# A graph layer on TensorE: features instead of mask rows on the partitions of the product

## The chip, the cores and the metric

The kernel runs on one core of one Trainium2 chip. The metric is the time of one execution in device microseconds (us). Three runs of the kernel before took 909.89, 909.89 and 910.0 us; the median is 909.89. The trace comes from one further execution, which took 910.26 us.

## The reference

The layer takes x (8192 nodes x 256 features, f32), adj (8192 x 8192, int32, 0 or 1, mostly 0) and four small weights.

```python
def _L0_gnn_ref(x, adj, W_self, b_self, W_nb, b_nb, W_comb, b_comb):
    mask = (adj > 0).astype(x.dtype)
    deg = jnp.sum(mask, axis=1, keepdims=True)
    agg = mask @ x / jnp.maximum(deg, 1.0)
    self_f = x @ W_self + b_self
    nb_f = agg @ W_nb + b_nb
    combined = jnp.concatenate([self_f, nb_f], axis=-1)
    out = combined @ W_comb + b_comb
    return jax.nn.relu(out)
h = jnp.maximum(_layernorm(x, axis=-1), 0.0)
x = x + _L0_gnn_ref(h, adj, ...)
```

Nearly all of the work is `mask @ x`: 8192 x 8192 by 8192 x 256. adj alone is 268 MB of reads.

## The kernel before

**Algebra.** The small weights are multiplied in the kernel, so that out = x + relu(own + (mask @ z) / deg + c), with own = h @ (W_self W_comb's upper half), z = h @ (W_nb W_comb's lower half), and c a row of constants. `mask @ z` is done by Strassen's method: nodes are split into two halves of 4096 and features into two halves of 128, and seven products M1 to M7 of 4096 x 4096 by 4096 x 128 take the place of eight. Their z operands are sums and differences of blocks of z. Their mask operands O1 to O7 are bytes of the type fp8: the blocks A11 and A22 of the mask as bytes with the sign bit set (129 for a one), A12 and A21 as plain ones, and differences by bitwise XOR of those. z is held as two f16 parts, high and low, so that each row of a z operand has 256 columns, 128 high and 128 low (`t16`).

**Before the products.** 32 iterations j, each on a pair of row tiles (128 rows from each half of the nodes), make h and z: layer norm (VectorE, ScalarE and GpSimd), transposition (`turn`, L559), the projections (`project`, 12 matmuls of 512 columns, L577), their eviction by ScalarE (L464), the sums of z's blocks on GpSimd (`combine`, L404 and L406), and the split into high and low (L470 by ScalarE, L701 by VectorE). own is stored to the output's place in DRAM (`store_own`, on SyncE's queue) and read back later. There are three buffers for these (`kept`, RING = 3). Tables by iteration (FORM_STEPS_S, FORM_STEPS_V, NEXT_STEPS_V, DIFFERENCE_STEPS, NEXT_LOADS) put the first mask operands and loads among the iterations.

**The products.** There are 64 steps, two to each of 32 rounds. A round makes 128 rows of each half of the output; its two steps are the halves of the sum over nodes, 16 tiles of 128 each. In a step the four blocks A22, A11, A12, A21 (1 MB each, 128 x 2048 int32) come in through `stage`, one buffer for each block, on SyncE's queue. VectorE turns A22 and A11 into bytes (`form`, L714), ScalarE A12 and A21 (`form`, L478, a steep sigmoid, into `plain`, two buffers). VectorE makes two XORs of two operands each (L729, L732) and O1 (L735). Then TensorE makes the seven products in the order M4, M3, M5, M2, M6, M7, M1 (L635): the mask tile of 128 x 128 bytes is the stationary operand, the 256 columns of z the moving one, so a result has mask rows on its partitions and features along its columns. In M2, M3, M4 and M5 a 257th column of ones (`set_ones`, GpSimd) yields the degrees.

**The end of a round.** ScalarE copies the low columns out of PSUM, VectorE adds them to the high ones (L745, L763), takes the reciprocal of two degrees per partition (L749, L751), makes Strassen's sums, scales them by the degree's reciprocal, a scalar for each partition, adds own, and adds x (L793 to L818). SyncE stores 256 KB for each round. The last round ends with `finish_last` (L825 to L856).

What orders the work is the program order of each engine, with semaphores between: no scheduler is involved. A product waits for its operand, and at the start of a round for its bank to be emptied; a load of a block waits for the conversion that read its buffer.

## Time and profile before

| | us |
|---|---|
| median of three runs | 909.89 |
| profiled execution | 910.26 |
| its span in the trace | 908.4 |
| TensorE, matmuls | 894.4 busy (98%), 7726 instructions |
| VectorE | 638.1 busy (70%) |
| ScalarE | 379.6 busy (42%) |
| GpSimd | 93.6 busy (10%), all before the products |
| DMA, mean over the span | 344 GB/s of 312.76 MB |

The span is the time from the first to the last instruction of the profiled execution; 1.86 us of its 910.26 lie outside. Engines are named PE (matmuls), PEld (weight loads, beside PE), DVE (VectorE), ACT (ScalarE), POOL (GpSimd) and SPq (SyncE's queue). Matmuls overlap, so the busy time of PE is made of the stretches in which at least one was in progress, and the mean duration of one is longer than the distance from one start to the next. "Idle before" is time in which an engine waited, with what released it. L635 is line 635 of the kernel before; in what follows, line numbers of the changed kernel are its own.

### The profile page before, as it was taken

The numbers are of one execution on the slowest core, as the hardware profiler recorded it, in microseconds if no ns is written. First come the engines' busy times: TensorE is split into PE (matmuls) and PEld (weight loads), VectorE is DVE, ScalarE is ACT, GpSimd is POOL, SyncE is SP. The second block draws the span as 40 slices with busy tenths as digits, with TensorE's granted clock in tenths as the row PEclk, the third lists the DMA queues.
The fourth block names the chain that finished last, engine by engine and source line by source line (L and its number), as shares of the span: only waits on it lengthen the run. The fifth ranks groups of instructions, "written<-read, shape, count | busy, mean of one in ns | idle before, by whom it ended". The sixth has DMA issues, their size and how long they took to land. (4 is left out here: it accounts for less than half of the span.)

```text
span 908.4 us, 18518 instructions
## 1 busy us (share of the span) xinstructions
PE 894.4 (98%) x7726; PEld 755.3 (83%) x7726; DVE 638.1 (70%) x1238; ACT 379.6 (42%) x325; POOL 93.6 (10%) x122
## 2 busy tenths in 40 slices
PE   7999899999999999999999999999999999999997
PEld 5555488888888888888888888888888888888886
DVE  5999866777676666667776676666666677667763
ACT  3999853333333333333333333333333333333320
POOL 3888830000000000000000000000000000000000
PEclk9999999999999999999999999999999999999999
DMA  6586779999999999999999999999999999999940
GB/s 214 174 287 235 267 249 417 398 409 405 377 378 374 377 385 380 382 379 371 366 376 373 365 376 367 379 374 389 374 391 359 380 376 368 375 371 371 372 198 13
DMA packets 61506, 312.76 MB, mean 344 GB/s; under 512 B 6896, under 2 KB 8304, under 8 KB 28656
## 3 DMA queue, kind: packets, MB, share of 16 engines
q1 hardware_dynamic: 60880, 311.06, 87.9%
q8 instruction: 61, 1.00, 0.4%
q10 hardware_dynamic: 544, 0.52, 0.2%
q14 instruction: 21, 0.17, 0.1%
HBM read 294.78 MB, written 16.78 MB: 343 GB/s over the span
## 5 line engine op out<-in xcount | busy, mean ns | idle before, releaser
L635 PE MATMUL banks<-t,operands 128*128 128x257 f16 x7168 | 786.2, 272 | 0.1
L635 PEld LDWEIGHTS banks<-t,operands 128*128 128x128 fp8e4 x7168 | 695.3, 97 | 91.1 <-issue 0.3
L478 ACT ACTIVATE plain<-stage,few 128x2048 uint8<-128x2048 int32 x128 | 256.1, 2002 | 312.7 <-DMA stage<-in_adj_dram 311.4
L714 DVE TENSOR_SCALAR operands<-stage 128x2048 uint8<-128x2048 int32 x128 | 156.6, 1230 | 33.7 <-DMA stage<-in_adj_dram 33.6
L729 DVE TENSOR_TENSOR operands<-plain,operands 128x1024 uint32<-128x1024 uint32 x64 | 78.5, 1226 | 73.2 <-PE banks L635 67.3
L745 DVE TENSOR_TENSOR work<-banks,work 128x512 f32<-128x512 f32 x32 | 22.1, 692 | 134.2 <-ACT work L529 134.2
L577 PE MATMUL banks<-t,xh 128*128 128x512 f16 x384 | 87.6, 379 | 1.0 <-DVE xh L695 1.0
L732 DVE TENSOR_TENSOR operands<-plain,operands 128x1024 uint32<-128x1024 uint32 x64 | 78.2, 1222 | 0.0
L577 PEld LDWEIGHTS banks<-t,xh 128*128 128x128 f16 x384 | 37.5, 98 | 40.1 <-DVE xh L695 1.2
L529 ACT ACTIVATE work<-banks 128x516 f32<-128x516 f32 x32 | 19.2, 600 | 99.8 <-PE banks L635 99.8
L533 ACT ACTIVATE work<-banks 128x256 f32<-128x256 f32 x31 | 11.9, 383 | 82.1 <-PE banks L635 82.1
L735 DVE SCALAR_TENSOR_TENSOR operands<-operands 128x512 uint32<-128x512 uint32 x64 | 44.1, 688 | 0.0
L695 DVE SCALAR_TENSOR_TENSOR xh<-banks,xh 128x512 f16<-128x512 f32 x32 | 21.9, 684 | 5.8 <-ACT xh L455 5.7
L701 DVE TENSOR_TENSOR t<-operands,t 128x896 f16<-128x896 f32 x22 | 24.5, 1115 | 1.7 <-ACT t L470 1.6
L651 DVE BATCH_NORM_STATS2 few<-t 128x6 f32<-128x256 f32 x60 | 21.9, 411 | 4.6 <-DMA t<-in_x_dram 4.6
L464 ACT ACTIVATE operands<-banks 128x1024 f32<-128x1024 f32 x22 | 22.6, 1025 | 5.7 <-PE banks L577 2.8
L559 PEld LDWEIGHTS banks<-ident,t 128*128 128x128 f32 x120 | 14.3, 141 | 12.7 <-ACT t L448 4.7
L406 POOL TENSOR_TENSOR operands<-operands 128x256 f32<-128x256 f32 x22 | 24.6, 1119 | 1.7
L559 PE MATMUL banks<-ident,t 128*128 128x128 f32 x120 | 18.3, 275 | 5.3 <-DVE xh L695 1.8
L470 ACT ACTIVATE t<-operands 128x896 f16<-128x896 f32 x22 | 20.8, 948 | 3.1 <-POOL operands L406 3.1
L448 ACT ACTIVATE t<-t,few 128x256 f32<-128x256 f32 x30 | 17.8, 601 | 10.1 <-DVE few L683 10.1
L772 DVE SCALAR_TENSOR_TENSOR own<-own,c_row 128x512 f32<-128x512 f32 x32 | 21.9, 684 | 0.0
(78 smaller groups left out, 360.1 us busy)
## 6 DMA issues: line engine op xcount, KB each, us to landing
stage<-in_adj_dram SPq DMA_DIRECT2D x256, 1024.0 KB, 9.2
xh<-in_x_dram SPq DMA_DIRECT2D x32, 256.0 KB, 8.6
own<-out_dram SPq DMA_DIRECT2D x32, 256.0 KB, 10.0
out_dram<-xh SPq DMA_DIRECT2D x31, 256.0 KB, 5.7
t<-in_x_dram SPq DMA_DIRECT2D x30, 256.0 KB, 4.6
out_dram<-operands SPq DMA_DIRECT2D x22, 256.0 KB, 2.5
out_dram<-work SPq DMA_DIRECT2D x10, 256.0 KB, 2.2
plain<-in_x_dram SPq DMA_DIRECT2D x2, 256.0 KB, 5.4
```

The lines of the kernel that those rows point to most:

```text
L406: pool.tensor_tensor(z[:, 5:7, :], z[:, 0:4:3, :], z[:, 4:5, :].to_broadcast([P, 2, P]), ALU.add).then_inc(combined, 1)
L464: act.activation(kept[j % RING][:, 0:4 * D].rearrange("p (a t w) -> p t a w", a=2, t=2), pair_ps[j % RING][:, :, :].rearrange("p t (a w) - ...
L478: act.activation(plain[:, i % 2, b - A12, :].bitcast(U8), stage[:, b, :], ACT.Sigmoid, bias=steep, scale=STEEP, saturate=False).then_inc(f ...
L559: mm = pe.transpose(turn_ps[j % 2][:, at:at + P], x_tile(j, t)[:, half * P:(half + 1) * P], ident[:, :])
L577: mm = pe.matmul(pair_ps[j % RING][:, t, :].rearrange("p (a n) -> p a n", a=2), h_t[:, j % RING, i, t, half, :], w12[:, w, half, :].rearra ...
L635: mm = pe.matmul(banks[:, n, 0:width], bytes_of[:, k, :], t16[:, KQ * h + k, SLOT[n], 0:width], start=(h == 0 and k == 0), stop=(h == 1 an ...
L701: dve.tensor_tensor(t16[:, j, :, P:D], kept_z(j), t16[:, j, :, 0:P], ALU.subtract).then_inc(t_low, 1)
L714: dve.tensor_scalar(operand(i, o).bitcast(U8), stage[:, b, :], 0.0, float(MINUS_ONE_BYTE), ALU.is_gt, ALU.mult).then_inc(formed_v, 1)
L729: dve.tensor_tensor(slots[i % 2][:, 0:2, :], plain[:, i % 2, :, :], twice(a11), ALU.bitwise_xor).then_inc(operand_ready, 1)
L732: dve.tensor_tensor(slots[i % 2][:, 2:4, :], plain[:, i % 2, :, :], twice(a22), ALU.bitwise_xor).then_inc(operand_ready, 1)
L735: dve.scalar_tensor_tensor(operand(i, O1), a22, SIGN_OFF, a11, ALU.bitwise_and, ALU.bitwise_xor).then_inc(operand_ready, 1)
L745: dve.tensor_tensor(prod_a[:, :, 0:P], banks[:, M2:M2 + 4, 0:P], prod_a[:, :, 0:P], ALU.add).then_inc(merged_a, 1)
```

## The change

**Products.** z becomes the stationary operand (128 x 128 f16, high and low apart) and the mask bytes the moving one, 512 rows at a time. A result has features on its partitions and 512 mask rows along its columns. High and low are added up in the same PSUM bank. There are 8 rounds of 512 rows of each half, and 8 steps (parts) to a round, each of 4 tiles of nodes; still 64 steps with four blocks of 1 MB.

**Degrees.** They now vary along the columns, and are counted from the mask's bytes: in each step VectorE takes the sign bit off A11 and A22 (bitwise AND, L815) and adds A12 and A21 as 16-bit words (L828); GpSimd adds up the four tiles of the step and the running total in three 32-bit additions (`add_up`, L414, L422, and L425 or L420). Once a round ScalarE converts the totals (L523), TensorE multiplies them with a matrix of ones, two matmuls of 512 columns (`spread_total`, L700), and VectorE holds the results (L837) and takes the reciprocal of 1024 elements (L841).

**Ends of rounds.** ScalarE copies M4 and M3 whole; VectorE takes M5, M2, M6, M7 and M1 from PSUM in eight additions of 512 (L847 to L866) during the round's last step, and in steps 1 and 3 of the next round scales, adds own and adds x. ScalarE applies relu with the constants as its bias. own, x and the result move as 1 MB each, once a round, on ScalarE's queue. x comes in a second time, transposed on the host, and the output is transposed on the host.

**Buffers.** `plain` has one buffer instead of two: ScalarE's conversion of step i waits for VectorE's XORs and addition of step i-1. `prepare(i)` (AND, two XORs, addition, O1) waits for GpSimd's additions of step i-1.

**Before the products.** A projection is 24 matmuls of 256 columns. VectorE makes all of step 0's operands, with everything of steps 0 and 1 in iterations 25 to 31; six adjacency loads stand at iterations 26 to 31. `store_own` writes runs of 512 bytes.

**The end.** The last two steps are reordered: the products M4, M3, M5, M2 of both, then M1, M6, M7 of both, with the two degree matmuls between.

The core of the diff; the finish of the last round, the removed sums of a round, declarations and renamed buffers are left out, lines that are only empty too.

```diff
-HALVES_OF_K = 2
...
-SPAN = KQ * P
+ROUNDS = 8
+PARTS = 8
+STEPS = ROUNDS * PARTS
+K_TILES = 4
+ROWS = 512
+SPAN = K_TILES * ROWS
...
-FORM_STEPS_S = {20: A12, 23: A21}
-FORM_STEPS_V = {19: A22, 21: A11}
-DIFFERENCE_STEPS = {29: 0, 30: 1, 31: 2}
-NEXT_STEPS_V = {25: A22, 28: A11}
+FORM_STEPS_V = {25: A22, 26: A11}
+PLAIN_STEPS_V = {27: A12, 28: A21}
+NEXT_STEPS_V = {29: A22, 30: A11}
+PREPARE_STEP = 31
...
-NEXT_LOADS = {20: (1, A22), 22: (1, A11), 23: (1, A12), 25: (1, A21), 27: (2, A22), 29: (2, A11)}
+NEXT_LOADS = {26: (1, A22), 27: (1, A11), 28: (1, A12), 29: (1, A21), 30: (2, A22), 31: (2, A11)}
+LAST_BASE = 7 * (STEPS - 2)
...
+                at = slice(j % K_TILES * P, (j % K_TILES + 1) * P)
                 sp.wait_ge(evicted, j + 1)
-                sp.dma_start(out[j, :, :], kept[j % RING][:, 0:2 * D]).then_inc(own_stored[j % RING], DONE)
...
+                sp.dma_start(out[j // K_TILES, :, :, at], kept[j % RING][:, 0:2 * D].rearrange("p (b m) -> p b m", b=4)
+                             ).then_inc(own_stored[j % RING], DONE)
...
+            def add_up(i):
+                r, part = divmod(i, PARTS)
+                pool.wait_ge(joined, i + 1)
+                pool.tensor_tensor(counts_4[:, :, 0:2, :], counts_4[:, :, 0:2, :], counts_4[:, :, 2:4, :], ALU.add
+                                  ).then_inc(quartered, 1)
+                pool.wait_ge(quartered, i + 1)
+                if part == 0:
+                    if r > 0:
+                        pool.wait_ge(total_cast, r)
+                    pool.tensor_tensor(total_4, counts_4[:, :, 0, :], counts_4[:, :, 1, :], ALU.add).then_inc(counted, 1)
+                else:
+                    pool.tensor_tensor(counts_4[:, :, 0, :], counts_4[:, :, 0, :], counts_4[:, :, 1, :], ALU.add
+                                      ).then_inc(halved, 1)
+                    pool.wait_ge(halved, i - r)
+                    pool.tensor_tensor(total_4, total_4, counts_4[:, :, 0, :], ALU.add).then_inc(counted, 1)
...
-                if i == 1:
-                    act.wait_ge(h_turned, PAIRS)
-                if i >= 2:
-                    act.wait_ge(operand_ready, 3 * (i - 2) + 2)
-                act.activation(plain[:, i % 2, b - A12, :].bitcast(U8), stage[:, b, :], ACT.Sigmoid, bias=steep, scale=STEEP,
+                act.wait_ge(operand_ready, 3 * (i - 1) + 2)
+                act.wait_ge(joined, i)
+                act.activation(plain[:, b - A12, :].bitcast(U8), stage[:, b, :], ACT.Sigmoid, bias=steep, scale=STEEP,
                                saturate=False).then_inc(formed_s, 1)
...
+            for s in range(STEPS):
+                r, part = divmod(s, PARTS)
+                if part == PARTS - 1 and r < ROUNDS - 1:
+                    copy(r, M4)
+                    copy(r, M3)
+                if s + 2 < STEPS:
+                    form_both(s + 2)
+                if r == 0 and part == 2:
+                    load_own(0)
+                if part == PARTS - 2:
+                    cast_total(r)
+                if part == 2 and r > 0:
+                    load_again(r - 1)
+                    rectify(r - 1, 0)
+                    rectify(r - 1, 1)
+                if part == 4 and r > 0:
+                    store(r - 1)
+                    load_own(r)
+            r = ROUNDS - 1
...
-                        mm = pe.matmul(pair_ps[j % RING][:, t, :].rearrange("p (a n) -> p a n", a=2), h_t[:, j % RING, i, t, half, :],
...
+                        pe.matmul(into[:, 1, t * D:(t + 1) * D], h_t[:, j % RING, i, t, half, :],
+                                  w12[:, w, half, (1 + t) * D:(2 + t) * D], start=(at == 0), stop=(at == len(steps) - 1))
+                for f in range(2):
+                    for at, (half, i, w) in enumerate(steps):
+                        mm = pe.matmul(into[:, 0, f * D:(f + 1) * D].rearrange("p (t m) -> p t m", t=2),
+                                       w12[:, w, half, W_OWN + f * P:W_OWN + (f + 1) * P], h_t[:, j % RING, i, :, half, :],
                                        start=(at == 0), stop=(at == len(steps) - 1))
...
-                                   start=(h == 0 and k == 0), stop=(h == 1 and k == KQ - 1))
+                if r == 0 and n == M4:
+                    pe.wait_ge(t_low, K_TILES * (part + 1))
+                bytes_of = operand(i, OPERAND[n]).bitcast(FP8).rearrange("p (k m) -> p k m", k=K_TILES)
+                for k in range(K_TILES):
+                    for low in range(2):
+                        mm = pe.matmul(banks[:, n, :], t16[:, K_TILES * part + k, SLOT[n], low * P:(low + 1) * P],
+                                       bytes_of[:, k, :], start=(part == 0 and k == 0 and low == 0),
+                                       stop=(part == PARTS - 1 and k == K_TILES - 1 and low == 1))
...
+                pe.matmul(banks[:, SPREAD, :], ones[:, :], total_16[:, t, :], start=True, stop=True).then_inc(spread, 1)
...
+            for s in range(STEPS - 2):
+                r, part = divmod(s, PARTS)
+                for at, n in enumerate(ORDER):
+                    product(r, part, n)
+                    if part == PARTS - 1 and at == 1:
+                        spread_total(r, 0)
+                    if part == 0 and r > 0 and at == 3:
+                        spread_total(r - 1, 1)
+            r = ROUNDS - 1
+            for n in LAST_OUTER:
+                product(r, PARTS - 2, n)
+            for n in LAST_OUTER:
+                product(r, PARTS - 1, n)
+                if n == M3:
+                    spread_total(r, 0)
+            spread_total(r, 1)
+            for n in LAST_INNER:
+                product(r, PARTS - 2, n)
+                product(r, PARTS - 1, n)
...
+            def prepare(i):
...
+                dve.wait_ge(formed_v, 2 * (i + 1))
+                if i >= 1:
+                    dve.wait_ge(counted, i)
                 else:
...
-                dve.tensor_tensor(prod_a[:, :, 0:P], banks[:, M2:M2 + 4, 0:P], prod_a[:, :, 0:P], ALU.add).then_inc(merged_a, 1)
...
-                dve.reciprocal(rdeg, deg_held).then_inc(rdeg_ready, 1)
...
+                    dve.wait_ge(h_turned, PAIRS)
+                dve.tensor_scalar(counts[:, :, :], operands[:, i % 2, PLACE_OF[O3]:PLACE_OF[O3] + 2, :], SIGN_OFF, None,
+                                  ALU.bitwise_and).then_inc(absolute, 1)
+                if i >= 2:
+                    dve.wait_ge(product_done, 7 * (i - 1))
+                if i == 0:
+                    dve.wait_ge(formed_p, 2)
+                else:
+                    dve.wait_ge(formed_s, 2 * i)
+                dve.tensor_tensor(operands[:, i % 2, 0:2, :], plain[:, :, :], twice(a11), ALU.bitwise_xor
+                                  ).then_inc(operand_ready, 1)
+                dve.tensor_tensor(operands[:, i % 2, 2:4, :], plain[:, :, :], twice(a22), ALU.bitwise_xor
+                                  ).then_inc(operand_ready, 1)
+                dve.wait_ge(absolute, i + 1)
+                dve.tensor_tensor(counts_2, counts_2, plain_2, ALU.add).then_inc(joined, 1)
+                dve.scalar_tensor_tensor(operand(i, O1), a22, SIGN_OFF, a11, ALU.bitwise_and, ALU.bitwise_xor
+                                         ).then_inc(operand_ready, 1)
+            def hold_degree(r, t):
+                dve.wait_ge(spread, 2 * r + t + 1)
+                if r > 0:
+                    dve.wait_ge(scaled, 2 * r)
+                dve.tensor_scalar(rdeg[:, t, :], banks[:, SPREAD, :], 1.0, MASK_UNIT, ALU.max, ALU.mult).then_inc(deg_held, 1)
+            def invert(r):
+                dve.wait_ge(deg_held, 2 * (r + 1))
+                dve.reciprocal(rdeg, rdeg).then_inc(rdeg_ready, 1)
...
+                dve.tensor_tensor(work[:, 0:2, :], work[:, 0:2, :], both(1), ALU.mult).then_inc(scaled, 1)
...
+            for s in range(STEPS - 2):
+                r, part = divmod(s, PARTS)
+                base = {n: 7 * s + at + 1 for at, n in enumerate(ORDER)}
+                prepare(s + 1)
+                form(s + 2, A22)
+                form(s + 2, A11)
+                if part == PARTS - 1:
+                    hold_degree(r, 0)
+                    take_outer(r, base)
+                    take_inner(r, base)
+                if part == 0 and r > 0:
+                    hold_degree(r - 1, 1)
+                    invert(r - 1)
+                if part == 1 and r > 0:
+                    add_to_own(r - 1)
+                if part == 3 and r > 0:
+                    add_x(r - 1)
+            prepare(STEPS - 1)
```

VectorE's program, two steps of the kernel before: a round's last sums (L811 to L818), the operands of two steps (L729 to L735), and the conversions (L714); `own` and `xh` are results on their way out.

```order
L714 TENSOR_SCALAR operands<-stage 128x2048
L811 SCALAR_TENSOR_TENSOR own<-banks,few,own 128x128 x2
L815 SCALAR_TENSOR_TENSOR own<-banks,few,own 128x128 x2
L818 SCALAR_TENSOR_TENSOR xh<-own,xh 128x2x128
L729 TENSOR_TENSOR operands<-plain,operands 128x1024
L732 TENSOR_TENSOR operands<-plain,operands 128x1024
L735 SCALAR_TENSOR_TENSOR operands<-operands 128x512
L714 TENSOR_SCALAR operands<-stage 128x2048 x2
L729 TENSOR_TENSOR operands<-plain,operands 128x1024
L732 TENSOR_TENSOR operands<-plain,operands 128x1024
L735 SCALAR_TENSOR_TENSOR operands<-operands 128x512
L772 SCALAR_TENSOR_TENSOR own<-own,c_row 128x512
```

The same engine in the changed kernel, from the last two of a round's eight additions from PSUM through the first step of the next round; `counts` holds the mask counts, `arena` the sums, degrees and own.

```order
L864 TENSOR_TENSOR arena<-banks,arena 128x512
L866 TENSOR_TENSOR arena<-banks,arena 128x512
L815 TENSOR_SCALAR counts<-operands 128x1024
L823 TENSOR_TENSOR operands<-plain,operands 128x1024
L825 TENSOR_TENSOR operands<-plain,operands 128x1024
L828 TENSOR_TENSOR counts<-counts,plain 128x2048
L829 SCALAR_TENSOR_TENSOR operands<-operands 128x512
L794 TENSOR_SCALAR operands<-stage 128x2048 x2
L837 TENSOR_SCALAR arena<-banks 128x512
L841 RECIPROCAL arena<-arena 128x1024
```

A step's operands now take five instructions instead of three, the sums of a round come in one place per eight steps, and the reciprocal of 1024 elements stands behind the second degree matmul's result.

GpSimd in the changed kernel, from the last sums of z on; in the kernel before its program ends there, with memsets of ones.

```order
L385 TENSOR_TENSOR arena<-arena 128x128
L387 TENSOR_TENSOR arena<-arena 128x256
L414 TENSOR_TENSOR counts<-counts 128x2x256
L420 TENSOR_TENSOR total<-counts 128x256
L414 TENSOR_TENSOR counts<-counts 128x2x256
L422 TENSOR_TENSOR counts<-counts 128x2x128
L425 TENSOR_TENSOR total<-total,counts 128x256
```

The first two rows are the last pair's sums of z; then come a round's first step with two additions, and every other step with three, which GpSimd did not have.

VectorE's last instructions in the changed kernel, from the second degree matmul's result on; `stage` there holds x, on its way out.

```order
L837 TENSOR_SCALAR arena<-banks 128x512
L841 RECIPROCAL arena<-arena 128x1024
L964 TENSOR_TENSOR arena<-arena 128x512
L966 TENSOR_TENSOR arena<-arena 128x512
L969 TENSOR_TENSOR arena<-arena 128x512
L971 TENSOR_TENSOR arena<-arena 128x512
L974 TENSOR_TENSOR arena<-banks,arena 128x512
L975 TENSOR_TENSOR arena<-banks,arena 128x512
L978 TENSOR_TENSOR stage<-stage,arena 128x1024
L980 TENSOR_TENSOR arena<-arena 128x512
L982 TENSOR_TENSOR arena<-arena 128x512
L985 TENSOR_TENSOR arena<-banks,arena 128x512
```

Where the kernel before has instructions of 128 elements in `finish_last`, there are now instructions of 512, with eight more behind these (L987 to L1003).

## Rows read from the trace of the kernel before

**Rows 1.** Page, busy us, share of the span and instructions of each engine.
```profile
PE 894.4 (98%) x7726; PEld 755.3 (83%) x7726; DVE 638.1 (70%) x1238; ACT 379.6 (42%) x325; POOL 93.6 (10%) x122
```

**Rows 2.** Groups by line (out<-in, count | busy us, mean ns | idle): the products.
```profile
L635 PE MATMUL banks<-t,operands 128*128 128x257 f16 x7168 | 786.2, 272 | 0.1
L635 PEld LDWEIGHTS banks<-t,operands 128*128 128x128 fp8e4 x7168 | 695.3, 97 | 91.1 <-issue 0.3
```

**Rows 3.** Stretches: us, busy PE, PEld, DVE, ACT, POOL (count); clock, DMA share, GB/s.
```profile
140.00:150.00 10.00, 10.00 (x93) 8.83 (x92) 6.58 (x16) 3.01 (x4) 0.00 (x0) 1.00 1.02 419
600.00:700.00 100.00, 100.00 (x914) 88.46 (x912) 67.65 (x129) 37.41 (x25) 0.00 (x0) 1.00 0.96 374
```

**Rows 4.** Waits of SyncE's queue: waited for, us in total, times, longest us.
```profile
SPq L312 <- DVE operands L714: 397.3, 120, 7.6
```

**Rows 5.** Timeline (start us, us, engine, line), one pair's projection.
```profile
14.29 5.34 PE L577 MATMUL banks<-t,xh 128*128 128x512 f16 x24
```

**Rows 6.** Durations of line 577, ns, smallest/median/largest.
```profile
L577 PEld LDWEIGHTS banks<-t,xh x384: 95/98/98, 14.1 to 116.9; 128*128 128x128 f16 x192
L577 PE MATMUL banks<-t,xh x384: 379/379/389, 14.3 to 117.1; 128*128 128x512 f16 x192
```

**Rows 7.** Stretches before the products, columns as in rows 3.
```profile
52.00:82.00 30.00, 30.00 (x161) 16.24 (x159) 27.66 (x62) 28.33 (x39) 26.83 (x32) 1.00 0.83 299
82.00:117.00 35.00, 32.15 (x164) 16.24 (x162) 30.58 (x44) 31.01 (x42) 29.33 (x31) 1.00 0.69 242
```

**Rows 8.** DMA issues: out<-in, queue, count, KB each, median us to landing.
```profile
out_dram<-operands SPq DMA_DIRECT2D x22, 256.0 KB, 2.5
```

**Rows 9.** Groups by line: mask conversions, XORs, O1, and sums on PSUM.
```profile
L478 ACT ACTIVATE plain<-stage,few 128x2048 uint8<-128x2048 int32 x128 | 256.1, 2002 | 312.7 <-DMA stage<-in_adj_dram 311.4
L714 DVE TENSOR_SCALAR operands<-stage 128x2048 uint8<-128x2048 int32 x128 | 156.6, 1230 | 33.7 <-DMA stage<-in_adj_dram 33.6
L729 DVE TENSOR_TENSOR operands<-plain,operands 128x1024 uint32<-128x1024 uint32 x64 | 78.5, 1226 | 73.2 <-PE banks L635 67.3
L735 DVE SCALAR_TENSOR_TENSOR operands<-operands 128x512 uint32<-128x512 uint32 x64 | 44.1, 688 | 0.0
L745 DVE TENSOR_TENSOR work<-banks,work 128x512 f32<-128x512 f32 x32 | 22.1, 692 | 134.2 <-ACT work L529 134.2
L763 DVE TENSOR_TENSOR work<-banks,work 128x256 f32<-128x256 f32 x31 | 12.9, 416 | 0.0
```

**Rows 10.** Durations of GpSimd's f32 additions, ns, smallest/median/largest.
```profile
L406 POOL TENSOR_TENSOR operands<-operands x22: 726/900/1660, 23.7 to 119.9; 128x256 f32<-128x256 f32 x22
L404 POOL TENSOR_TENSOR operands<-operands x22: 452/463/1398, 23.1 to 118.6; 128x128 f32<-128x128 f32 x22
```

**Rows 11.** Timeline from 107 to 113 us, GpSimd and VectorE.
```profile
107.57 0.88 POOL L404 TENSOR_TENSOR operands<-operands 128x128 f32<-128x128 f32 x1 [1.36 <-ACT operands L464]
...
108.06 1.48 DVE L714 TENSOR_SCALAR operands<-stage 128x2048 uint8<-128x2048 int32 x1
...
111.06 1.47 DVE L729 TENSOR_TENSOR operands<-plain,operands 128x1024 uint32<-128x1024 uint32 x1
...
111.53 1.59 POOL L406 TENSOR_TENSOR operands<-operands 128x256 f32<-128x256 f32 x1
```

**Rows 12.** Durations of two-element instructions, ns, smallest/median/largest.
```profile
L751 DVE RECIPROCAL few<-few x32: 165/167/167, 138.8 to 900.1; 128x2 f32<-128x2 f32 x32
L749 DVE TENSOR_SCALAR few<-few x32: 168/169/170, 138.6 to 899.9; 128x2 f32<-128x2 f32 x32
L746 DVE TENSOR_TENSOR few<-work x32: 150/152/153, 138.4 to 899.7; 128x2 f32<-128x2 f32 x32
```

**Rows 13.** Timeline of the end, TensorE and VectorE.
```profile
871.82 31.83 PE L635 MATMUL banks<-t,operands 128*128 128x257 f16 x289
...
900.96 0.61 DVE L793 SCALAR_TENSOR_TENSOR own<-work,few,own 128x128 f32<-128x128 f32 x2
...
905.96 0.29 DVE L856 SCALAR_TENSOR_TENSOR xh<-own,xh 128x128 f32<-128x128 f32 x1
```

566 lines of the change are left out of this document (255 added, 311 removed).

## The prediction

> **What bounds the kernel now.** I read the busy shares first, then the groups of instructions by line, the stretches, the waits, and the timeline of the last microseconds. TensorE is busy 98% of the span [rows 1]. One line makes up 786.2 us of it: 7168 matmuls with 0.1 us of idle time before them [rows 2]. In a middle stretch TensorE is busy 100 us of 100 and loads 912 stationary tiles, one for each matmul, at a granted clock of 1.00, so one mask product of 256 or 257 columns costs 109.6 ns [rows 3]. VectorE is busy 68 us of the same 100, ScalarE 37. The waits of SyncE's queue show why: its loads wait 397.3 us until VectorE has freed a block [rows 4]. The DMA engines are 0.96 busy there at 374 GB/s; the stretch from 140 to 150 us shows that they can do 419 [rows 3]. So the kernel is bound by how many columns TensorE streams, with VectorE and DMA behind it at a distance that has to be worked out. All sums are against the profiled execution's 910.26 us (span 908.4, 1.86 outside it), 0.37 above the median of the runs.
>
> **The products.** 64 steps x 7 products x 4 k-tiles x 2 (high and low part) make 3584 matmuls of 512 columns, and 16 more spread the degrees: 3600 in place of 7168. A dense run of 24 matmuls of 512 columns lasts 5.34 us [rows 5], the last of them 379 ns [rows 6], so one start follows another by (5.34 - 0.379) / 23 = 0.2157 us. 3600 x 0.2157 = 776.5 us against 786.2: **-9.7 us**. No row shows fp8 bytes as the moving side. Weight loads of fp8 and of f16 take 97 and 98 ns [rows 2, 6], so a narrower element is not read more slowly, and I exclude a loss. From 109.6 to 215.7 ns the cost is 0.415 ns for each further column, the 2.4 GHz level, so there is nothing to gain beyond it either. The weight loads, half as many and each under a 216 ns matmul, stay hidden.
>
> **Before the products.** Each of 32 pairs now has 24 matmuls of 256 columns in place of 12 of 512: 24 x 0.1096 = 2.630 against 12 x 0.2157 = 2.588 us. TensorE is full from 52 to 82 us [rows 7], so this is on the path: 32 x 0.04 = **+1.3 us**. ScalarE loses two mask conversions of 2.0 us here, VectorE gains two of 1.23 [rows 9] and all of step 0's preparation at iteration 31; six adjacency loads stand in a row at iterations 26 to 31, and each store is cut into runs of 512 bytes. A pair takes 3.0 us (161 matmuls, 16 a pair, in 30 us); a block of 1.05 MB and a store of 0.26 MB in that time are 437 GB/s, above the 419 seen. A store has three pairs, 9 us, before its buffer is wanted again, and lands in 2.5 us [rows 8], so I take nothing. The bounds: -2.9 us (the 35 - 32.15 us of idle time between 82 and 117 us vanishes) to +6 us (the stores' slack is used up in the last pairs).
>
> **What has to stay hidden: VectorE and GpSimd.** A step is 56 x 0.2157 = 12.08 us of TensorE. VectorE's part of it by rows [rows 9]: two conversions of 1.230, two XORs of 1.226, the instruction for O1 of 0.688. New are the bitwise AND of 1024 words and the addition of 2048 halfwords. For the AND, a one-source instruction like the conversion (2048 in 1.230), half the length gives 0.70; at XOR's rate it is 1.23; I take 0.70, since that row is the nearest in kind. For the addition, XOR's rate of one element a cycle gives 2.30 (1.226 + 2 x 0.538, the step from 512 to 1024 elements), the conversion's rate 1.23. I take 1.23, which the engine reaches for as many elements in the conversion's row, and keep 2.30. Sum per step: 2.46 + 2.45 + 0.69 + 0.70 + 1.23 = 7.5 us.
> The Trainium skill, "VectorE: DVE Perf Modes", section on the perf-mode tier table, has a two-tensor operation at two elements a cycle when the elements are 16 bits wide, 1224 ns for 2048. By it the addition would be 1.22 us; no run here shows it yet.
> GpSimd's three additions have 512, 256 and 256 words. Its f32 additions take 0.452 us at the least for 128 and 0.726 for 256 [rows 10], 0.274 more for each 128, so 1.27 + 0.73 + 0.73 = 2.7 us; but the longest of the same shape take 1.40 and 1.66. The timeline shows why: VectorE's conversion at 108.06 takes 1.48 in place of 1.23 while a GpSimd addition is in progress, and GpSimd's addition at 111.53 takes 1.59 because it gets going only when the XOR of 111.06 has ended [rows 11]. Each holds the other up for about its length, so I count both in one row: 10.2 us a step of 12.08.
> Each round of 8 steps (8 x 12.08 + 2 x 0.22 = 97.1 us) adds on VectorE ten instructions of 512 elements on PSUM, 0.69 each; four of 1024, 1.23 each; one of 2048, 2.30: 14.1 us, and the reciprocal of 1024. Its row, two elements in 167 ns, lies next to a one-source instruction of the same size, 169 ns, and 15 ns above a two-source one, 152 ns [rows 12]. By the first it costs 0.16 us and a cycle an element, the step of 0.538 us for 512: 1.2 us. By the second it costs 7.5 ns more for each element: 8.9. I take 1.2, the row that it is nearest to, and keep 8.9. Together 8 x 10.2 + 14.1 + 1.2 = 96.9 us; GpSimd's additions in the two steps where VectorE works on PSUM or inverts run beside it, -5.4: **91.5 of 97.1 us**. It stays hidden, with 5.6 us a round to spare. A preparation starts a step before its operand is wanted, so lateness within a round is carried too. Of the new waits, ScalarE's conversions stand behind VectorE's addition of the step before, and behind them the copies of M4 and M3 that free two banks, and SyncE's next loads: XORs, addition and conversions, 2.45 + 1.23 + 2 x 2.0 = 7.7 us, close within 12.08. VectorE's AND waits for GpSimd's 2.7 us, which end long before.
>
> **The end.** Now 4.75 us pass from TensorE's last product (871.82 + 31.83 = 903.65) to the end of the span, of them 2.15 after VectorE's last instruction (905.96 + 0.29) [rows 13]. After the change six products, 48 x 0.2157 = 10.35 us, stand behind the second matmul of the degrees. VectorE has behind it, in order: two takes and the holding of the degree, the reciprocal, eleven instructions of 512 and one of 1024. Consecutive ones overlap by about 0.09 (two of 0.35 in 0.60 or 0.61 us), so 0.60 each: 14 x 0.60 + 1.14 + 1.2 = 10.7 us, 0.4 us after TensorE. Then one wait for ScalarE's Relu of 512 (taken as VectorE's 0.69, with 0.1 for the signals) and an addition of 0.60, six halves of 256 elements (0.416 alone [rows 9], 0.33 in a row: 2.0), a Relu of a half (0.4), and the store as now, 2.15: 6.3 us in place of 4.75: **+1.6**.
> Sum: 910.3 - 9.7 + 1.3 + 1.6 = **903.5 us**. Its own range is 900 (the idle time between 82 and 117 us goes) to 908.
>
> **The rivals.**
> 1. *The reciprocal is slow, and the kernel slower than before.* At 8.9 us the end grows by 7.7, since nothing hides it there: 911.2. In each round the row becomes 91.5 + 7.7 = 99.2 of 97.1 us, and TensorE waits 2.1 us in each of 7 rounds for a bank that VectorE has not emptied: 926. It decides from 6.8 us on (1.2 and the 5.6 to spare), where the rounds overflow; at 8.0 the end alone has used up the gain. For it speak the 15 ns above the two-source row, against it the 2 ns below the one-source row. Chance 0.24, of it 0.10 for a cost at the end alone, if the rounds have more to spare than I count. The Trainium skill, "VectorE: DVE Perf Modes", section on the fixed hardware budget, says that reciprocal is an iterative division with a repeat count of 8. If that means eight cycles an element, 1024 of them would be an estimated 8.5 us; two elements can't show it.
> 2. *VectorE and GpSimd overflow without it*: the halfword addition at 2.30 adds 8.6 us a round, 100.1 of 97.1, 3.0 x 7 = 21 us: 925. Integer additions on GpSimd at half again the f32 time would do as much (8 x 1.35 = 10.8 us). For it: neither form has a row. Against: both assumed rates have one. Chance 0.10.
> 3. *The transfers become the bound.* A round moves 32 blocks of 1.049 MB and 3 MB more: 36.7 MB in 97.1 us, 378 GB/s. If the 374 of the steady stretch were the limit, a round would take 98.1, 8 us more in all: 911.5. For it: the busy share of 0.96. Against: 419 in another stretch, and the 397.3 us in which SyncE's queue waits for VectorE and not the reverse. Chance 0.10.
> 4. *The pairs' stretch is held up* by stores and by VectorE's fuller iterations 25 to 31, near the upper bound: +5 us, 908.5, no change that can be told. Chance 0.08.
>
> **How the numbers follow.** My forecast has 0.48. About 0.2%, 1.8 us, is what a measurement of this kernel can tell from no change: under 908.1 is faster, above 911.7 slower. Faster: the forecast and a third of rivals 3 and 4, 0.54. Same: a third of rivals 3 and 4 each, rounded, and a reciprocal that costs only the end, 0.18. Slower: what is left of rivals 1 to 4, 0.28. The range 898 to 926 reaches to the two overflows as priced; it leaves out what of rivals 1 and 2 costs more than that, and a little below, together 0.15.
>
> **What would show it.** Right: 3584 matmuls in the product line with some 773 us busy and no idle time before them; the halfword addition and the reciprocal near 1.2 us; 6 to 7 us from the last product to the end. Wrong: products that wait for VectorE once a round (slow reciprocal or addition) or a reciprocal of many microseconds; a first product later than 120 us (rival 4); conversions that wait for mask blocks while TensorE waits for VectorE (rival 3).

## The result and the profile after

The changed kernel takes 959.92 us (median of 4 runs, 955.99 to 962.44) against 909.89: slower, with a ratio of 1.0546 (95% interval 1.0508 to 1.0584). The forecast was 903.5 us, with a range of 898 to 926.

The page of the changed kernel, busy shares and the DMA engines' busy tenths in 40 slices; they answer to [rows 1].

```profile
PE 903.7 (94%) x4550; PEld 453.2 (47%) x4550; DVE 744.9 (78%) x799; ACT 373.2 (39%) x303; POOL 342.8 (36%) x283
...
DMA  5694789997899779996999679987999699978931
```

TensorE is no longer full, and no other engine is: VectorE has 78%. The DMA engines, which were steadily at 9 tenths during the products before, fall to 6 or 7 once a round. The costliest groups show what stands around this; they answer to [rows 2, 9, 10, 12].

```profile
L687 PE MATMUL banks<-operands,t 128*128 128x512 fp8e4 x3584 | 792.0, 384 | 4.0 <-DVE arena L848 3.7
L462 ACT ACTIVATE plain<-stage,few 128x2048 uint8<-128x2048 int32 x126 | 246.4, 1996 | 515.4 <-DVE counts L828 459.5
L414 POOL TENSOR_TENSOR counts<-counts 128x512 uint32<-128x512 uint32 x64 | 123.0, 1921 | 545.2 <-DVE counts L828 545.2
L794 DVE TENSOR_SCALAR operands<-stage 128x2048 uint8<-128x2048 int32 x128 | 188.2, 1482 | 161.6 <-DMA stage<-in_adj_dram 160.3
L828 DVE TENSOR_TENSOR counts<-counts,plain 128x2048 uint16<-128x2048 uint16 x64 | 77.9, 1217 | 0.0
...
L841 DVE RECIPROCAL arena<-arena 128x1024 f32<-128x1024 f32 x8 | 52.4, 6553 | 0.3
...
L700 PE MATMUL banks<-arena,ones 128*128 128x512 f16 x16 | 7.1, 443 | 33.0 <-ACT arena L523 33.0
```

ScalarE's conversions, which before waited 311.4 us for mask blocks [rows 9], now wait 459.5 us for VectorE's addition. VectorE's conversions wait 160.3 us for mask blocks (33.6 before, [rows 9]) and have become slower, 1482 ns for 1230 in the mean. The reciprocal takes 6.55 us. The waits of SyncE's queue answer to [rows 4]:

```profile
SPq L314 <- ACT plain L462: 605.9, 124, 12.7
```

Before, its loads waited most of all for VectorE's conversions, 397.3 us and 7.6 at the longest; now they wait 605.9 us for ScalarE's, 12.7 at the longest, and these wait for VectorE's addition. The queue takes the blocks of a step in the order A12, A21, A22, A11, so that a late conversion of ScalarE's A12 holds up all four.

Where the 50.6 us between the two spans are: the first product starts at 114.1 us (117.3 before), -3.2; the products take 831.8 us from there (786.3), +45.5; 13.1 us follow them (4.75), +8.3. In the stretch of the products, 114 to 946 us, TensorE is busy for 794.9 us of 832: it stands still for 37.1 us.

The timeline of VectorE and ScalarE behind a round's last additions from PSUM, in the changed kernel (start us, us, engine, line).

```profile
426.95 0.68 DVE L866 TENSOR_TENSOR arena<-banks,arena 128x512 f32<-128x512 f32 x1
...
430.42 1.22 DVE L828 TENSOR_TENSOR counts<-counts,plain 128x2048 uint16<-128x2048 uint16 x1
...
431.75 3.90 ACT L462 ACTIVATE plain<-stage,few 128x2048 uint8<-128x2048 int32 x2 [13.04 <-DVE counts L828]
432.16 3.96 DVE L794 TENSOR_SCALAR operands<-stage 128x2048 uint8<-128x2048 int32 x2
...
436.75 6.55 DVE L841 RECIPROCAL arena<-arena 128x1024 f32<-128x1024 f32 x1
...
446.03 1.22 DVE L828 TENSOR_TENSOR counts<-counts,plain 128x2048 uint16<-128x2048 uint16 x1
...
447.36 3.89 ACT L462 ACTIVATE plain<-stage,few 128x2048 uint8<-128x2048 int32 x2 [11.71 <-DVE counts L828]
```

The same time in stretches of 4 us (columns as in rows 3).

```profile
430.00:434.00 4.00, 4.00 (x20) 1.77 (x19) 4.00 (x4) 2.25 (x2) 2.21 (x2) 1.00 0.07 27
434.00:438.00 4.00, 4.00 (x20) 1.86 (x19) 3.97 (x4) 1.65 (x1) 2.62 (x2) 1.00 0.78 276
438.00:442.00 4.00, 4.00 (x21) 1.77 (x19) 4.00 (x1) 0.00 (x0) 0.00 (x0) 1.00 1.02 422
...
446.00:450.00 4.00, 4.00 (x21) 1.78 (x19) 4.00 (x5) 2.64 (x2) 2.60 (x2) 1.00 0.00 0
```

ScalarE converts two blocks right behind each addition L828 and then stands still until the next. VectorE converts its own two in the same 4 us. So all four block buffers come free at once; the loads then run at 422 GB/s, fill them, and stop: from 446 to 450 us nothing is loaded, since every buffer waits for VectorE, which was in the reciprocal. TensorE does not feel it here (4.00 of 4.00). It pays at the end of the round, where the missing time has used up its stock of operands: the 33.0 us in the row of the degree matmuls L700 above. These wait for ScalarE's L523, which converts the totals that GpSimd makes behind the same late addition L828.

### The profile page after: what moved, and what is told of

It is laid out like the page before. It is cut to its first block, busy times and chain, and to the rows that moved or that the text cites. A ratio compares the mean times of both kernels' runs of the same rounds, so it can differ in the third digit from the quotient of the medians.

```text
span 959.0 us, 11646 instructions
## 1 busy us (share of the span) xinstructions
PE 903.7 (94%) x4550; PEld 453.2 (47%) x4550; DVE 744.9 (78%) x799; ACT 373.2 (39%) x303; POOL 342.8 (36%) x283
## 4 chain that ended last, share of the span: by engine, by line
DMA 34%; DVE 27%; issue 15%; PE 14%; ACT 5%; POOL 4%; SPq 1%; ACTq 1%; DVEq 0%; POOLq 0%
DMA stage<-in_adj_dram 32%; PE banks L687 13%; DVE operands L794 8%; DVE operands L825 3%; ACT plain L462 3%; DVE counts L828 3%; DVE counts L815 1%; DVE few L731 1%; DVE t L781 1%; SPq L314 1%; DVE arena L876 1%; DMA out_dram<-arena 1%; DVE operands L829 1%; DVE arena L882 1%; DVE arena L837 1%
## 5 line engine op out<-in xcount | busy, mean ns | idle before, releaser
L687 PE MATMUL banks<-operands,t 128*128 128x512 fp8e4 x3584 | 792.0, 384 | 4.0 <-DVE arena L848 3.7
L687 PEld LDWEIGHTS banks<-operands,t 128*128 128x128 f16 x3584 | 354.2, 99 | 438.9 <-issue 25.4
L462 ACT ACTIVATE plain<-stage,few 128x2048 uint8<-128x2048 int32 x126 | 246.4, 1996 | 515.4 <-DVE counts L828 459.5
L414 POOL TENSOR_TENSOR counts<-counts 128x512 uint32<-128x512 uint32 x64 | 123.0, 1921 | 545.2 <-DVE counts L828 545.2
L794 DVE TENSOR_SCALAR operands<-stage 128x2048 uint8<-128x2048 int32 x128 | 188.2, 1482 | 161.6 <-DMA stage<-in_adj_dram 160.3
L828 DVE TENSOR_TENSOR counts<-counts,plain 128x2048 uint16<-128x2048 uint16 x64 | 77.9, 1217 | 0.0
L422 POOL TENSOR_TENSOR counts<-counts 128x256 uint32<-128x256 uint32 x56 | 62.3, 1113 | 4.4
L815 DVE TENSOR_SCALAR counts<-operands 128x1024 uint32<-128x1024 uint32 x64 | 44.2, 691 | 24.5 <-POOL total L425 23.1
L425 POOL TENSOR_TENSOR total<-total,counts 128x256 uint32<-128x256 uint32 x56 | 59.5, 1062 | 4.4
L841 DVE RECIPROCAL arena<-arena 128x1024 f32<-128x1024 f32 x8 | 52.4, 6553 | 0.3
L622 PE MATMUL banks<-t,arena 128*128 128x256 f16 x384 | 47.2, 273 | 1.0 <-DVE arena L775 1.0
L626 PE MATMUL banks<-arena,t 128*128 128x256 f16 x384 | 47.2, 273 | 0.0
L700 PE MATMUL banks<-arena,ones 128*128 128x512 f16 x16 | 7.1, 443 | 33.0 <-ACT arena L523 33.0
L451 ACT ACTIVATE arena<-banks 128x1024 f32<-128x1024 f32 x32 | 32.8, 1024 | 12.4 <-DVE t L781 9.4
```

The lines of the kernel that those rows point to most:

```text
L414: pool.tensor_tensor(counts_4[:, :, 0:2, :], counts_4[:, :, 0:2, :], counts_4[:, :, 2:4, :], ALU.add).then_inc(quartered, 1)
L422: pool.tensor_tensor(counts_4[:, :, 0, :], counts_4[:, :, 0, :], counts_4[:, :, 1, :], ALU.add).then_inc(halved, 1)
L425: pool.tensor_tensor(total_4, total_4, counts_4[:, :, 0, :], ALU.add).then_inc(counted, 1)
L462: act.activation(plain[:, b - A12, :].bitcast(U8), stage[:, b, :], ACT.Sigmoid, bias=steep, scale=STEEP, saturate=False).then_inc(formed_s, 1)
L622: pe.matmul(into[:, 1, t * D:(t + 1) * D], h_t[:, j % RING, i, t, half, :], w12[:, w, half, (1 + t) * D:(2 + t) * D], start=(at == 0), sto ...
L626: mm = pe.matmul(into[:, 0, f * D:(f + 1) * D].rearrange("p (t m) -> p t m", t=2), w12[:, w, half, W_OWN + f * P:W_OWN + (f + 1) * P], h_t ...
```

## The experiments

The medians of the kernel before beside these runs were 909.9 to 910.6 us.

**First four: which part of the chain.** The reciprocal made cheap:

```diff
-                dve.reciprocal(rdeg, rdeg).then_inc(rdeg_ready, 1)
+                dve.tensor_scalar(rdeg, rdeg, 0.5, None, ALU.mult).then_inc(rdeg_ready, 1)
```

> The reciprocal of 1024 is replaced by a multiplication of as many (so the sums are not divided by the degree). Three theories. Ring: each mask block has one buffer, so load, conversion and VectorE's preparation follow each other in a ring of about 10.5 us a step; what VectorE does besides in the last step of a round and the first two of the next is added to it, the loads stand still meanwhile and cannot make it up. Sum: VectorE, held up by GpSimd, is simply full, and only its total counts. Place: TensorE's in-order program stands still at the degree matmuls (33 us and half clock after them), whatever VectorE does. Ring: 5.9 us less (6.55 to about 0.7) in 7 rounds and at the end, of it some 4 a round late in the ring: 960 - 7 x 4 - 6 = 926, 915 to 930. Sum: 960 - 8 x 5.9 = 913. Place: only the end gains, 954.

Measured 926.2 us. The ring theory holds; Sum (913) and Place (954) miss. That its 926 is met to the number is partly luck, as "some 4 a round" was a guess.

VectorE's work of a round's end spread over the round (the core of the edit; ScalarE's relu, its load of x and its store move with it):

```diff
-                    invert(r - 1)
-                if part == 1 and r > 0:
-                    add_to_own(r - 1)
-                if part == 3 and r > 0:
+                if part in (1, 2) and r > 0:
+                    invert(r - 1, part - 1)
+                if part == 3 and r > 0:
+                    scale(r - 1)
+                if part == 4 and r > 0:
+                    add_to_own(r - 1)
+                if part == 5 and r > 0:
```

> The same VectorE work, spread over a round: the reciprocal in two halves in steps 1 and 2, scaling in step 3, adding own in step 4, x in step 5 (were 0, 1, 1, 3). Ring: no step has more than about 3.3 us besides the preparation but the last of a round (5.5), so the loads hardly stop: 960 - 40 = 920, 910 to 930, and the DMA share in the formerly empty stretches rises from 0.77 to over 0.9. Sum: the same total, 960 within 5. Place: unchanged, 960 within 5.

Measured 943.5 us: between the ring's 920 and the 960 of the two others. Where the work stands matters, so a sum alone is not it, but the bursts are not the whole either: ScalarE still waited 459.9 us for the addition, and the DMA share between 426 and 476 us rose only from 0.77 to 0.83, not to the 0.9 expected.

Half of each mask block loaded:

```diff
-                sp.dma_start(stage[:, b, :], adj[i * 4 + b, :, :]).then_inc(stage_full[b], DONE)
+                wide = SPAN if i < 3 else SPAN // 2
+                sp.dma_start(stage[:, b, 0:wide], adj[i * 4 + b, :, 0:wide]).then_inc(stage_full[b], DONE)
```

> From step 3 on only half of each mask block is loaded (the other half keeps older data), everything else as it is. Ring: the loads are no longer what VectorE waits for, it can make up what a round's end costs: VectorE's waits for mask blocks fall from 160 us to under 20, TensorE's stops go, 915, 905 to 925. Sum: VectorE's work is the same, 955 to 960. Place: 950 to 960.

Measured 906.4 us, faster than the kernel before (ratio 0.9951, 0.9936 to 0.9965), with every instruction of VectorE, GpSimd and ScalarE in place. The row of waits of this kernel:

```profile
DVE operands L795 <- DMA stage<-in_adj_dram: 31.1, 17, 3.1
```

160.3 us of waiting for blocks have become 31.1. That VectorE is simply full is refuted: given its blocks early, it does all of this within TensorE's time. With whole blocks it is the loads, held up in between, that can't make up what they lose.

The first degree matmul of a round behind its last product:

```diff
-                    if part == PARTS - 1 and at == 1:
+                    if part == PARTS - 1 and at == 6:
                         spread_total(r, 0)
```

> The first degree matmul of a round stands behind the round's last product instead of behind its second; VectorE holds its result after the eight additions from PSUM instead of before. Place: the stops of 33 us before the degree matmuls and the half clock behind them go, 960 - 33 - 15 = 912, 905 to 925. Ring: TensorE is not in the ring; it then stops for operands instead, as long: 950 to 960. Sum: 950 to 960.

Measured 959.99 us, no change. The 33 us before the degree matmuls go elsewhere, into the products themselves (waits of TensorE, by line):

```profile
PEld banks L687 <- issue: 51.9, 70, 8.4
PE banks L687 <- DVE arena L848: 31.6, 7, 7.9
```

So Place falls: the stop at the degree matmuls in the profile above is where the lateness shows, not where it comes from.

**Next four: what holds the loads up.** A second buffer for ScalarE's byte masks, the core of the edit (the rest names the buffers, puts the second one behind the sums, and lets ScalarE's first conversion wait until the iterations have left that place):

```diff
-                act.wait_ge(operand_ready, 3 * (i - 1) + 2)
-                act.wait_ge(joined, i)
-                act.activation(plain[:, b - A12, :].bitcast(U8), stage[:, b, :], ACT.Sigmoid, bias=steep, scale=STEEP,
+                    act.wait_ge(operand_ready, 3 * (i - 2) + 2)
+                    act.wait_ge(joined, i - 1)
+                act.activation(plains[i % 2][:, b - A12, :].bitcast(U8), stage[:, b, :], ACT.Sigmoid, bias=steep, scale=STEEP,
```

> ScalarE's byte masks have two buffers again, nothing else changes. Two forms of the ring theory. Lock: ScalarE's conversions stand behind VectorE's addition (459.5 us of waits, against 56 for mask blocks), so all four block buffers come free within 4 us of each other and the loads stand still in between; with two buffers ScalarE waits for blocks instead (over 300 us), and the loads run on under VectorE's work at a round's end: 930, 915 to 945. Queue: the loads stand in one queue behind VectorE's conversions of A22 and A11, which are late all the same: 950 to 960.

Measured 915.5 us, 44.4 of the 50 us: more than Lock's 930, at the edge of its range. Waits of ScalarE and of SyncE's queue in this kernel (the two buffers have two names):

```profile
ACT arena L472 <- DMA stage<-in_adj_dram: 154.9, 51, 11.2
ACT plain L472 <- DMA stage<-in_adj_dram: 153.5, 48, 8.6
...
ACT plain L472 <- DVE counts L838: 66.4, 7, 9.7
```

```profile
SPq L317 <- DVE operands L804: 398.0, 120, 12.0
```

ScalarE waits for blocks again, 308 us, and the loads wait most of all for VectorE's conversions again, 398.0 us, as in the kernel before. Lock holds, Queue falls. With the spread work of the second run on top:

> Two buffers for ScalarE's byte masks, and VectorE's sums spread over a round as in the run before that came to 943. Lock: what was left of the standstill goes, 912, 905 to 920. Queue: 935 to 943, no better than spreading alone.

Measured 906.8 us, faster than the kernel before (ratio 0.9965, 0.9952 to 0.9978). Stretch of the products in this kernel:

```profile
114.00:892.00 778.00, 777.53 (x3604) 352.29 (x3601) 680.46 (x578) 284.78 (x168) 285.48 (x187) 1.00 0.94 368
```

TensorE is busy 777.5 of 778 us. Beside it VectorE has 680 us, 87%, and holds TensorE up once, for 0.3 us.

GpSimd's additions on two words, with the buffer as the change has it:

```diff
-                pool.tensor_tensor(counts_4[:, :, 0:2, :], counts_4[:, :, 0:2, :], counts_4[:, :, 2:4, :], ALU.add
+                pool.tensor_tensor(counts_4[:, 0, 0, 0:2], counts_4[:, 0, 0, 0:2], counts_4[:, 0, 2, 0:2], ALU.add
```

> GpSimd's additions are made on two words instead of 512 and 256 (the degrees are not counted), with the same waits. The conversions that run beside GpSimd fall from 1.48 us in the mean to 1.23 (31 us of VectorE in all), and VectorE's waits for GpSimd (23 us) go. If VectorE's late steps are what delays the loads, two thirds of this come back: 960 - 35 = 925, 915 to 935. If the slowed instructions lie where VectorE would wait for a block anyway: 950 to 960.

Measured 938.6 us, 21 less: outside both ranges, more than nothing and less than the 35 expected. Part of the slowed instructions stood where VectorE would have waited anyway: its conversions now wait 194.2 us for mask blocks instead of 160.3.

The reciprocal on ScalarE:

```diff
+                act.activation(rdeg, rdeg, ACT.Ln).then_inc(logged, 1)
+                act.wait_ge(logged, r + 1)
+                act.activation(rdeg, rdeg, ACT.Exp, scale=-1.0).then_inc(rdeg_ready, 1)
```

> The reciprocal is made on ScalarE as exp(-ln), two passes over 1024 elements, instead of on VectorE. If VectorE's 6.55 us are what counts and ScalarE has room (40% busy): as with the multiplication in its place, 926, and up to 4 more at the end, 924 to 932. If ScalarE's conversions behind it come late by its two passes and table loads (some 5 us a round): 940 to 955.

Measured 931.5 us, at the upper end of the first case (the runs lie between 925.7 and 938.6): ScalarE has room for most of it, and some 5 us of what the multiplication gave (926.2) are not gained.

**Is it the buffer alone?** The kernel before with one buffer (`plain[:, 0,` in place of `plain[:, i % 2,`, and the wait one step nearer):

> The kernel before with one buffer for ScalarE's byte masks instead of two. Lock: ScalarE's conversions wait for VectorE's XORs of the step before, the four block buffers come free together, and the loads stand still; VectorE has less beside its preparation here (5.6 us a step and 2 of sums, without GpSimd), so it costs less than the 44 us there: 925, 915 to 945. If it was the changed kernel's VectorE alone: 910, no change.

Measured 909.98 us, no change (ratio 1.0002, 0.9993 to 1.0011). The expected 925 was wrong, although the wait is there (waits, this kernel):

```profile
ACT plain L476 <- DVE operands L730: 332.1, 46, 10.5
```

332 us of ScalarE waiting for VectorE cost nothing here. So one buffer costs only together with something else. Two runs put the counting of the changed kernel, its AND, its addition and GpSimd's three, into the kernel before, where nothing uses the result, with two buffers and with one:

```diff
+                dve.tensor_scalar(counts[:, :, :], slots[i % 2][:, 5:7, :], SIGN_OFF, None, ALU.bitwise_and).then_inc(absolute, 1)
...
+                dve.tensor_tensor(c16, c16, plain[:, i % 2, :, :].rearrange("p t w -> p (t w)").bitcast(U16), ALU.add).then_inc(joined, 1)
```

> The kernel before with the counting work of the changed kernel added from step 1 on (AND, addition of halfwords, GpSimd's three additions; the counts are not used), ScalarE's masks in two buffers as they are. VectorE's 68% become some 90%. Hidden, as two buffers hide it in the changed kernel: 910 to 914. If VectorE overflows with its sums in every step: 920 to 940.

> The same with one buffer for ScalarE's masks. If one buffer and the counting work of every step are what costs: 930, 920 to 960. If one buffer costs only with bursts of 5 to 7 us at a round's end: 910 to 915, as this kernel has its sums in small pieces in every step.

Measured 910.7 us with two buffers (ratio 1.0002, 0.9992 to 1.0011) and 957.7 with one (1.0512, 1.0495 to 1.0528). The busy shares with two:

```profile
PE 895.3 (99%) x7726; PEld 757.5 (83%) x7726; DVE 837.5 (92%) x1364; ACT 379.2 (42%) x325; POOL 353.1 (39%) x311
```

And with one, the wait of ScalarE, and a stretch of 2 us:

```profile
ACT plain L488 <- DVE counts L758: 525.4, 61, 12.5
```

```profile
600.00:602.00 2.00, 2.00 (x21) 1.75 (x19) 2.00 (x2) 2.00 (x2) 1.92 (x2) 1.00 0.26 53
```

VectorE at 92% is free with two buffers, and the same work costs 47 us with one: the loads stop (0.26) while both engines convert. This is a loss of the change's size, with the same wait behind it, in a kernel with the old products, the old sums in every step and reciprocals of two elements: the bursts at a round's end are therefore not needed for one.

The changed kernel with one buffer, and neither the reciprocal nor GpSimd's additions:

> The changed kernel with one buffer, a multiplication in place of the reciprocal and GpSimd's additions on two words (neither degrees nor division). If the two add up: 959.9 - 33.7 - 21.3 = 905. If one buffer costs of itself what is left of the bursts (additions from PSUM, scaling, x): 910 to 925. A floor by TensorE is 114 + 778 + 8 + 2 = 902.

Measured 926.1 us, what the cheap reciprocal alone had given, and 1 us beyond the second case. The gains of 33.7 and 21.3 us don't add: 24 us above that floor of 902, 16 above the kernel before, stay with one buffer, VectorE's counting and the sums.

**The counting on GpSimd, with the second buffer.**

> Two buffers for ScalarE's byte masks, and GpSimd's additions on two words only (the degrees are not counted). With one buffer the same cut gave 21 us (959.9 to 938.6). If GpSimd's hold on VectorE costs only where VectorE is in the ring of the loads: 908, no more than 8 below 915.5 (the stop of 4.5 us and the half clock at the last degree matmuls). If it costs of itself: 895 to 902.

Measured 906.5 us, 9 below the 915.5, 1.5 below the first case's 908 and 4.5 above the second's range: with GpSimd's additions this kernel stops 4.46 us at the last degree matmuls, and without them it does not.

> Two buffers for ScalarE's byte masks, and all five additions of mask bytes on VectorE (the three of GpSimd as 1024, 512 and 512 halfwords, 0.63 + 0.36 + 0.36 = 1.35 us a step). GpSimd's three lengthen VectorE's instructions by some 0.5 to 1.5 us a step. If both come out even: 915, 910 to 920. If VectorE is the fuller by a microsecond a step where a round ends: 920 to 930.

Measured 910.0 us, at the lower edge of the first case: all five additions on VectorE are 5.5 us better than two there and three on GpSimd.

**A kernel that beats both.** Two buffers, spread work, and in the last round ScalarE's exp(-ln) in halves, with the finish ordered behind it:

```diff
+                act.activation(rdeg[:, t, :], rdeg[:, t, :], ACT.Ln).then_inc(logged, 1)
+                act.wait_ge(logged, t + 1)
+                act.activation(rdeg[:, t, :], rdeg[:, t, :], ACT.Exp, scale=-1.0).then_inc(rdeg_ready, 1)
```

> Two buffers for ScalarE's byte masks, VectorE's sums spread over a round (906.8 so far), and in the last round alone the reciprocal as exp(-ln) on ScalarE, in halves, with VectorE's finish reordered behind it. TensorE ran without a stop there; 13.1 us passed from its last product to the end, 6.6 of them the reciprocal. If the end is VectorE's sum of instructions: 906.8 - 6.6 = 900, 899 to 903. If it is the two table loads of ScalarE and the waits between the engines: 904 to 908.

Measured 900.18 us, ratio 0.9895 (0.988 to 0.9909). The timeline of its end:

```profile
881.42 10.52 PE L703 MATMUL banks<-operands,t 128*128 128x512 fp8e4 x48
...
882.61 0.68 DVE L853 TENSOR_SCALAR arena<-banks 128x512 f32<-128x512 f32 x1
883.21 0.68 DVE L984 TENSOR_TENSOR arena<-arena 128x512 f32<-128x512 f32 x1
...
885.46 0.63 ACT L598 ACTIVATE arena<-arena 128x512 f32<-128x512 f32 x1
...
894.57 0.82 DVE L1023 TENSOR_TENSOR stage<-stage,arena 128x256 f32<-128x256 f32 x2 [0.24 <-ACT arena L590]
```

VectorE goes on at once behind the held degree; the span ends at 898.4, 6.5 us after the last product (891.94) instead of 13.1.

## Why the prediction was wrong, step by step

**The products: right, once they are let run.** -9.7 us was the term for 3600 matmuls at 0.2157 us, 776.5 us. The two-buffer kernel with spread work makes them in 777.5 busy us. fp8 bytes as the moving side cost nothing.

**Before the products: the sign was wrong, by 4.5 us.** The forecast was +1.3 us with bounds of -2.9 and +6. The first product starts 3.2 us earlier, just beyond the lower bound. The projections' own term came out nearly: TensorE is busy 108.9 us before it, 0.8 more than before (108.1). What the forecast put at nothing is the idle time, which fell from 9.2 to 5.2 us. Between 82 us and the first product, where it stood at 2.85 us in [rows 7], it is 1.1 us (32 - 30.91) in the changed kernel:

```profile
82.00:114.00 32.00, 30.91 (x282) 27.62 (x280) 30.16 (x41) 26.65 (x37) 29.40 (x26) 1.00 0.56 181
```

The other 2.2 us of the 4.0 were gained in the first 52 us, for which the prediction had no term; no run here shows why.

**The step that failed: "XORs, addition and conversions, 2.45 + 1.23 + 2 x 2.0 = 7.7 us, close within 12.08."** The durations are right (1.22, 1.22, 1.22 and 3.9 us). What fails is that they were held to be the whole ring. VectorE works in order, so between one addition and the next also stand O1, both conversions with what GpSimd adds to them, the AND, and at a round's end the sums. From one conversion of ScalarE to the next 15.6 us pass in the timeline above (431.75 to 447.36), not 7.7. And the loads are in the ring too: each block has one buffer, so a conversion that is late is a load that is late, and the loads had little to make it up with: the prediction's own third rival had them at 378 GB/s of some 420. The sum for VectorE, "91.5 of 97.1 us", answered whether the work fits into a round. It does, even with the slow reciprocal: with half loads TensorE did not stop (906.4), and with the second buffer hardly (915.5). It did not answer when each piece must be done, and with one buffer that is what counts.

That lateness "is carried", as the prediction put it, holds for TensorE, which had operands in stock (4.00 of 4.00 us in the stretches above), but not for the loads.

**Rival 1, the slow reciprocal: true in kind, its mechanism only in part.** The row of two elements could not decide; 6.55 us lies between the bounds of 1.2 and 8.9, below the 6.8 from which the rival let the rounds overflow. Against a cheap instruction it costs 33.7 us in the changed kernel (959.9 to 926.2). But with two buffers and spread work the rounds carry it, and it costs the end alone: 906.8 with it there, 900.2 without it in the last round and with the finish ordered to suit. The Trainium skill, "VectorE: DVE Perf Modes", section on the fixed hardware budget, with its repeat count of 8, gave an estimate of 8.5 us. The measurement differs. The row of 512 elements, from the kernel with spread work:

```profile
443.14 3.34 DVE L841 RECIPROCAL arena<-arena 128x512 f32<-128x512 f32 x1
```

With 6.55 us for 1024 that is (6.55 - 3.34) / 512 = 6.27 ns an element, six times the 1.05 of an XOR (0.538 us for 512), and the measurement decides.

**Rival 2, the additions: no.** The halfword addition takes 1.217 us, as forecast (1.23). By the Trainium skill, "VectorE: DVE Perf Modes", section on the perf-mode tier table, it is 1224 ns, and the trace agrees. GpSimd's three take 1.65, 0.72 and 0.72 us where nothing disturbs them, 3.1 against the 2.7 forecast, and 4.1 in the mean. That mean is the "half again" from which the rival let the rounds overflow, but they do not: with half loads TensorE is busy 777.2 of 778 us beside the same additions. What they cost depends on the buffers: 21.3 us with one, 9.0 with two.

**Rival 3, the transfers: the right place, for another reason.** The DMA rate was not the limit (422 GB/s in the stretch above); the loads were held up. Loading half removed the loss, giving each load its buffer earlier did as well. "Conversions that wait for mask blocks while TensorE waits for VectorE" was named as its sign, and both are seen, the second by way of GpSimd and ScalarE, which make the degree totals. The 397.3 us in which SyncE's queue waits for VectorE [rows 4], which the prediction held against this rival, belong to the ring: a load starts only when a conversion has freed its buffer.

**Rival 4, a later first product: no.** It came earlier, as said above.

**The end: mis-sized.** +1.6 us was forecast, +8.3 measured, 13.1 us instead of 6.3. 5.4 us of the difference are the reciprocal (6.55 for 1.2), for which the rest of VectorE's finish waits; the other 1.4 us no run here takes apart.

What stays open: how the 47 us divide between VectorE's two counting instructions and GpSimd's three in the kernel with one buffer, and what sets the 24 us that remain in the changed kernel with one buffer and a cheap reciprocal. A second buffer for the mask blocks themselves, which would open the ring at another place, was not tried.

## What to carry to other kernels

When a change takes a buffer away, follow the ring that then closes: from the buffer's last reader back to its writer, through everything that stands between on the in-order engines, to the load that waits behind; a sum of busy time for each engine can't show it. Removing one buffer may cost nothing while an engine has room (910.0 with it gone), and adding work may cost nothing while the buffer is there (910.7); together they cost 5%. The engine that stops, and the place where it stops, say little: moving the degree matmuls changed nothing, and the cause stood in the row of another engine, whose wait had changed its releaser from a DMA to VectorE. That sign alone proves nothing either: the kernel before with one buffer shows it too, 332 us of it, at no cost. It asks for an experiment that gives the buffer back.

## What the runs showed of the hardware

**TensorE's clock after a stop.** Two stretches of the changed kernel, in a stop of 5.6 us and behind it (columns as in rows 3):

```profile
405.00:410.00 5.00, 0.00 (x0) 0.00 (x0) 2.54 (x3) 4.79 (x4) 3.82 (x3) 0.88 0.87 313
410.00:415.00 5.00, 4.79 (x12) 1.75 (x13) 4.96 (x6) 1.22 (x4) 0.22 (x1) 0.50 0.99 375
```

Behind the stop the granted clock is 0.50, the lower of its levels (1.2 GHz), and 12 matmuls start in 4.79 busy us, where 22 would at 0.2157 us each. So a stop is paid again behind it: over all the products TensorE is busy for 794.9 us, 17.4 more than the 777.5 of the kernel that does not stop. In the kernel before with counting and one buffer, TensorE stopped 30 times for VectorE, 2.2 us at most, and the mean clock of the whole span stayed at 1.00.

**VectorE beside GpSimd.** The conversion L794 takes 1.23 us in the median and up to 2.30 beside GpSimd's additions; the pair at 432.16 above takes 3.96 instead of 2.4. GpSimd's additions in the same microseconds:

```profile
431.71 1.65 POOL L414 TENSOR_TENSOR counts<-counts 128x512 uint32<-128x512 uint32 x1 [14.48 <-DVE counts L828]
...
433.44 1.59 POOL L422 TENSOR_TENSOR counts<-counts 128x256 uint32<-128x256 uint32 x1
...
435.11 1.59 POOL L425 TENSOR_TENSOR total<-total,counts 128x256 uint32<-128x256 uint32 x1
```

The two of 256 words take 1.59 us each, and 0.72 where nothing disturbs them. The Trainium skill, "SBUF — State Buffer", section on two separate sides, has the port pair of the two as an exclusive lock that the one to start first keeps for its whole instruction. The trace agrees: both engines' instructions grow while they overlap, VectorE's pair by some 1.5 us and GpSimd's two additions by 0.87 each.
